# Another order of TensorE's work in the loop over routed expert tiles

## The edit

TensorE's turn i is put in another order. Before, it was output of tile i, row transposes of i+3, first product of i+2, second transposes of i+1. After, it is first product of i+2, row transposes of i+3, second transposes of i+1, output of i. ScalarE's and VectorE's orders follow. In the gate, the transposes get two sets of three PSUM banks in place of one, and run two chunks ahead of the logits instead of one. The sync engine's and GpSimd's programs stay as they were.

```diff
-        pst, psx, psd, psh, pso = ps[:, 0:3, :], ps[:, 0:2, 0:2 * L], ps[:, 2:4, :], ps[:, 4:6, :], ps[:, 6:8, 0:D]
-        psg = [ps[0:P, 3 + i, 0:CT * NEXP] for i in range(2)]
-        psr = [ps[0:P, 5 + a, 0:2 * NEXP] for a in range(len(PARTS))]
+        pst, psx, psd, psh, pso = [ps[:, 0:3, :], ps[:, 3:6, :]], ps[:, 0:2, 0:2 * L], ps[:, 2:4, :], ps[:, 4:6, :], ps[:, 6:8, 0:D]
+        psg = [ps[0:P, 6 + i, 0:CT * NEXP] for i in range(2)]
+        psr = ps[0:P, 7, 0:2 * NEXP]
...
                 turn_in(0)
+                turn_in(1)
                 for a, (lo, hi) in enumerate(PARTS):
                     for c in range(lo // CT, hi // CT):
                         logits(c)
-                        if c + 1 < hi // CT:
-                            turn_in(c + 1)
+                        if c + 2 < hi // CT:
+                            turn_in(c + 2)
                     ranks(a)
-                    if hi < NT:
-                        turn_in(hi // CT)
+                    for c in range(hi // CT, min(hi // CT + 2, CHUNKS)):
+                        turn_in(c)
...
                     for c in range(UNROLL):
+                        hidden((c + 2) % UNROLL, e[c + 2])
+                        rows_in((c + 3) % UNROLL)
+                        turn_hidden((c + 1) % UNROLL)
                         output(c, e[c])
-                        rows_in((c + 3) % UNROLL)
-                        hidden((c + 2) % UNROLL, e[c + 2])
-                        turn_hidden((c + 1) % UNROLL)
                 e = expert_of_tiles(nc, expert, XT - UNROLL, UNROLL, mybir.EngineType.PE)
+                hidden(2, e[2])
+                rows_in(3)
+                turn_hidden(1)
                 output(0, e[0])
-                rows_in(3)
-                hidden(2, e[2])
-                turn_hidden(1)
-                output(1, e[1])
                 hidden(3, e[3])
                 turn_hidden(2)
+                output(1, e[1])
+                turn_hidden(3)
                 output(2, e[2])
-                turn_hidden(3)
                 output(3, e[3])
...
+                relu(0, expert_of_tiles(nc, expert, 0, 1, mybir.EngineType.Activation)[0])
                 with act.Fori(0, XT // UNROLL - 1) as it:
-                    e = expert_of_tiles(nc, expert, it * UNROLL, UNROLL, mybir.EngineType.Activation)
+                    e = expert_of_tiles(nc, expert, it * UNROLL + 1, UNROLL, mybir.EngineType.Activation)
                     for c in range(UNROLL):
-                        relu(c, e[c])
                         rows_T((c + 3) % UNROLL)
+                        relu((c + 1) % UNROLL, e[c])
...
                     for s in range(UNROLL):
+                        keep((s + 2) % UNROLL)
                         finish(s, e[s])
-                        keep((s + 2) % UNROLL)
```

More of the change, by code:

```diff
@@ L1971, in turn_in @@
                     pe.sem_inc(s_h, -1)
-                    turn(nc, h[:, c * CT:(c + 1) * CT, :], S.ident, pst).then_inc(s_t, 1)
+                    turn(nc, h[:, c * CT:(c + 1) * CT, :], S.ident, pst[c % 2]).then_inc(s_t, 1)
                 def logits(c):
@@ L1985, in ranks @@
                     pe.sem_inc(s_count, -1)
-                    nc.tensor.matmul(psr[a][:, 0:NEXP], earlier[0:P, 0:P], counts[:, :], start=True, stop=True)
-                    nc.tensor.matmul(psr[a][:, NEXP:2 * NEXP], S.ones[0:P, 0:P], counts[:, :], start=True, stop=True).then_inc(s_rank, 1)
+                    nc.tensor.matmul(psr[:, 0:NEXP], earlier[0:P, 0:P], counts[:, :], start=True, stop=True)
+                    nc.tensor.matmul(psr[:, NEXP:2 * NEXP], S.ones[0:P, 0:P], counts[:, :], start=True, stop=True).then_inc(s_rank, 1)
                 pe.wait_ge(s_w, 16 * 5)
@@ L2065, in turned_in @@
                     act.sem_inc(s_t, -1)
-                    turned(nc, pst, hT[c % 2]).then_inc(s_hT, 1)
+                    turned(nc, pst[c % 2], hT[c % 2]).then_inc(s_hT, 1)
                 def rows_T(s):
@@ L2093, in _ @@
                     rows_T(s)
+                relu(0, expert_of_tiles(nc, expert, 0, 1, mybir.EngineType.Activation)[0])
                 with act.Fori(0, XT // UNROLL - 1) as it:
-                    e = expert_of_tiles(nc, expert, it * UNROLL, UNROLL, mybir.EngineType.Activation)
+                    e = expert_of_tiles(nc, expert, it * UNROLL + 1, UNROLL, mybir.EngineType.Activation)
                     for c in range(UNROLL):
-                        relu(c, e[c])
                         rows_T((c + 3) % UNROLL)
-                e = expert_of_tiles(nc, expert, XT - UNROLL, UNROLL, mybir.EngineType.Activation)
-                relu(0, e[0])
+                        relu((c + 1) % UNROLL, e[c])
+                e = expert_of_tiles(nc, expert, XT - UNROLL + 1, UNROLL - 1, mybir.EngineType.Activation)
                 rows_T(3)
-                for s in range(1, UNROLL):
-                    relu(s, e[s])
+                relu(1, e[0])
+                relu(2, e[1])
+                relu(3, e[2])
             @block.vector
@@ L2146, in place @@
                     dve.wait_ge(s_rank, a + 1)
-                    link(TS(ntile[:, :], psr[a][:, NEXP:2 * NEXP], 0.5 / L, 0.5 - 0.5 / L, ALU.mult, ALU.add))
+                    link(TS(ntile[:, :], psr[:, NEXP:2 * NEXP], 0.5 / L, 0.5 - 0.5 / L, ALU.mult, ALU.add))
                     link(TS(ntile[:, :], ntile[:, :], MAGIC, MAGIC, ALU.add, ALU.subtract))
@@ L2152, in place @@
                     link(STT(out=adj[:, :], in0=adj[:, :], scalar=2.0 * L, in1=prev[:, :], op0=ALU.mult, op1=ALU.subtract))
-                    link(TT(adj[:, :], adj[:, :], psr[a][:, 0:NEXP], ALU.add))
+                    link(TT(adj[:, :], adj[:, :], psr[:, 0:NEXP], ALU.add))
                     link(TT(run[a][:, :, :], run[a][:, :, :], bc(adj[:, :], 2 * (hi - lo), 2), ALU.add))
@@ L2214, in _ @@
                     for s in range(UNROLL):
+                        keep((s + 2) % UNROLL)
                         finish(s, e[s])
-                        keep((s + 2) % UNROLL)
                 e = expert_of_tiles(nc, expert, XT - UNROLL, UNROLL, mybir.EngineType.DVE)
                 for s in range(UNROLL):
-                    finish(s, e[s])
                     if s < 2:
                         keep(s + 2)
+                    finish(s, e[s])
                 for s in range(UNROLL):
```

## The computation

```python
def _L1_ffn_ref(x, Wg, bg, bias, W1, b1, W2, b2):
    x_flat = x.reshape(-1, D_MODEL)                     # 3125 x 256, normalised
    gate_logits = x_flat @ Wg + bg + bias
    topk_vals, topk_idx = jax.lax.top_k(gate_logits, TOP_K)          # 2 of 8
    topk_w = jax.nn.softmax(topk_vals, axis=-1)
    combine = (jax.nn.one_hot(topk_idx, NUM_EXPERTS, dtype=x.dtype) * topk_w[..., None]).sum(axis=1)
    h = jax.nn.relu(jnp.einsum('td,edh->teh', x_flat, W1) + b1)      # 256 -> 512
    y = jnp.einsum('teh,ehd->ted', h, W2) + b2                       # 512 -> 256
    out = jnp.einsum('ted,te->td', y, combine)
    return out.reshape(x.shape)
```

## Baseline

| what | us |
|---|---|
| median of 3 runs (lowest to highest) | 3522.13 (3521.07 to 3523.5) |
| the profiled execution's own time, its span | 3525.92, 3524.2 |
| busy in the span: PE, DVE, ACT, POOL | 2543.7, 1915.6, 1400.5, 1524.7 |
| first logits of the gate start | 2994.37 |
| VectorE adds the gate's bias to the third chunk's logits | 3015.31 |
| first scatter of rows starts | 3029.31 |
| first row transposes, first output product, start of the last output matmul | 3079.8, 3089.1, 3475.3 |
| one turn of the loop, output product to output product (3273.36 to 3279.47) | 6.11 |
| busy from 3250 to 3300: PE, DVE, ACT | 35.69, 8.94, 12.14 |

### Its profile

How to read it: one execution, slowest core, us unless ns; L and a number is a source line. 1 busy time by engine, 2 the same in 40 slices (tenths; PEclk the granted TensorE clock), 3 DMA queues, 4 the chain that set the end, 5 groups by cost and what they waited for, 6 DMA issues and landing times. The chain is left out here.

```text
span 3524.2 us, 48414 instructions
## 1 busy us (share of the span) xinstructions
PE 2543.7 (72%) x10991; PEld 1906.0 (54%) x10992; DVE 1915.6 (54%) x5268; ACT 1400.5 (40%) x4244; POOL 1524.7 (43%) x1367
## 2 busy tenths in 40 slices
PE   0587777357666773479999983899999997377773
PEld 0443333145555553367777763777777776344442
DVE  9333323179999994422222122899999998311113
ACT  0221111045555551123333321788878775022221
POOL 4057777777777770000000001666666662410122
PEclk9888888679999997679999995999999999599997
DMA  4123333256666663040000003644444442221122
GB/s 136 38 86 116 114 115 116 104 172 182 178 179 182 182 179 91 0 97 1 0 0 0 0 0 125 202 125 125 125 125 125 125 125 55 58 61 43 54 74 84
DMA packets 183455, 343.58 MB, mean 97 GB/s; under 512 B 38028, under 2 KB 128640, under 8 KB 182135
## 3 DMA queue, kind: packets, MB, share of 16 engines
q0 software_dynamic: 79408, 220.16, 21.7%
q1 hardware_dynamic: 103989, 122.75, 10.9%
HBM read 247.00 MB, written 95.69 MB: 97 GB/s over the span
## 5 line engine op out<-in xcount | busy, mean ns | idle before, releaser
L1628 POOL DMA_INDIRECT e_got<-table,e_take x416 | 491.0, 1180 | 904.3 <-DVE e_take L1757 647.8
L784 POOL DMA_INDIRECT e_x<-table,e_rec x416 | 488.8, 1175 | 142.4 <-issue 113.3
L611 POOL DMA_INDIRECT edge_records<-pm_rec,pm_put x392 | 376.2, 960 | 234.6 <-POOLq L609 118.8
L802 PE MATMUL e_pss<-e_msg_a,e_same 128*125 128x256 f32 x832 | 283.8, 426 | 258.1 <-PEq L799 258.1
L802 PEld LDWEIGHTS e_pss<-e_msg_a,e_same 128*125 128x125 f32 x832 | 165.4, 209 | 321.9 <-issue 296.8
L821 ACT ACTIVATE e_prod<-e_x,e_rec 128x64 f32<-128x64 f32 x1248 | 308.9, 334 | 0.0
L1261 ACT ACTIVATE m_hid<-m_psh,m_bn 128x375 f32<-128x375 f32 x320 | 178.6, 608 | 321.7 <-ACTq L1256 321.7
L649 PE MATMUL pm_psw<-pm_M,pm_r 128*128 128x512 f32 x392 | 230.3, 718 | 94.7 <-PEq L646 93.7
L1195 DVE SCALAR_TENSOR_TENSOR x_nodes<-m_pso,m_weights,x_nodes 125x256 f32 (+1 forms) x200 | 82.0, 477 | 374.8 <-DVEq L1191 374.8
L803 PE MATMUL e_pss<-e_msg_b,e_same 128*125 128x256 f32 x832 | 274.0, 414 | 0.0
L1675 PE MATMUL e_pss<-sums,e_same 128*125 128x256 f32 x832 | 253.9, 387 | 2.7 <-PEq L1672 2.7
(11 more groups left out here) (353 smaller groups left out, 5373.1 us busy)
## 6 DMA issues: line engine op xcount, KB each, us to landing
e_rec<-edge_records SPq DMA_DIRECT2D x104, 536.0 KB, 4.3
mw<-in_fW SPq DMA_DIRECT2D x16, 512.0 KB
ro_rows<-rows_by_expert SPq DMA_DIRECT2D x64, 128.0 KB, 2.1
out_by_expert<-ro_y SPq DMA_DIRECT2D x64, 128.0 KB, 1.7
e_x<-table,e_rec POOLq DMA_INDIRECT x416, 3.5
e_got<-table,e_take POOLq DMA_INDIRECT x416, 3.4
rows_by_expert<-sums SPq DMA_DIRECT2D x4, 1600.0 KB, 21.9
edge_records<-pm_rec,pm_put POOLq DMA_INDIRECT x392, 2.4
```

The lines of the kernel that those rows point to most:

```text
L611: pool.indirect_dma_start(S.rec, bass.IndirectOffsetOnAxis(put[e.slot][:, j:j + 1], 0), rec[e.slot][:, j, :], None).then_inc(out[e.slot], 16)
L784: pool.indirect_dma_start(x[e.slot][:, j, :], None, S.table1, bass.IndirectOffsetOnAxis(idx[:, j, D:D + 1], 0)).then_inc(x_in[e.slot], 16)
L802: nc.tensor.matmul(to, same[s][:, j, :], ma[s][:, j, C:C + D], start=True, stop=False)
L1628: pool.indirect_dma_start(got[s][:, j, C:C + T2], None, S.table2, bass.IndirectOffsetOnAxis(take[s][:, j:j + 1], 0)).then_inc(got_in[s], 16)
```

## A guess before measuring

The prediction took a one-turn cycle through output, store and load to bound the loop. Terms of +29 us for 60 turns, -7 at the end, +2 gate and +2 start gave +26 us: 3548 us, range 3526 to 3574.

## Timing with the edit

Slower: a run takes 1.3% more time than it did.

The changed kernel takes 3569.12 us (median of 4 runs, 3567.8 to 3571.13) beside 3522.82 us for the kernel before (median of 4). The ratio is 1.0128, with a 95% interval of 1.0113 to 1.0143: about 46 us slower. The profiled execution took 3571.13 us, its span is 3569.3 us.

A forecast was written before the change was run, and what follows sets the result against it.

The forecast's parts named there:

- The turn of about 6.6 us: Routed loop: a one-turn cycle from output product through store and load to the next output, about 6.6 us against 6.11.
- the wake-up of 0.1 to 0.2 us: Routed loop: the step between a load's landing and the row transposes, counted as about 0.1 to 0.2 us.
- the sum had +29: Routed loop: the longer turn over 60 turns adds 29 us.
- the last three turns: Loop's end: three turns have no load to wait for and lose the ReLU stall, about -7 us.
- the gate: Gate: first logits wait for the second chunk's norm and transposes, so the scatter starts about 2 us later.
- the pipeline's start: Start of the routed loop's pipeline: costs about 2 us more.
- The way to the other side: Routed loop: rows usable 0.7 us sooner give 5.9 us turns, ending near 3506 us; faster by over 0.2%: chance 0.13.

## Looking back

### Why the prediction was right, and which term it lacked

**The main cause.** The kernel became 46 us slower (3522.82 to 3569.12 us) because each row load is issued behind a store that waits for the output product, and the new order put that output directly ahead of the first product and the row transposes that need the load. This closes a cycle of one turn. With the load issued ahead of the store and nothing else altered, the changed kernel took 3397.88 us, with turns of 4.10 us and no wait for the load. The same swap in the old order left the time at 3524.64 us beside 3523.58. So it is the pairing of the two orders, not either one. About half of the 46 us is the longer turn itself, which the prediction counted; the other half is a clock that fell with the new wait, which it did not: with that wait filled by unused products and the clock at 1.00 the kernel took 3546.92 us.

**The turn of about 6.6 us.** The prediction added the steps from one output product to the next: 2.20 to the addition, 0.42 for it, 0.39 and 0.64 to the store's and the load's issue, 2.1 to landing, and about 0.8 for wake-up and transposes. The mechanism was right. One turn at full clock measured 6.53 us by the same steps. No row gives the wake-up of 0.1 to 0.2 us by itself; landing and wake-up together measured 2.17 us. The row transposes, which the rows named for them do not show, took 0.25 us up to the second transposes. With the wait filled with products that nobody reads, which held the clock at 1.00, the first 60 turns took 394.1 us, 6.57 each, beside 368.35 us and 6.14 before: +25.8 us where the sum had +29. That kernel's 3546.92 us lies 1 us from the forecast of 3548, but so close a match is partly luck: its usual turn was shorter than the sum's, and longer turns at the start and beside the gathers made up for it.

**The term that was missing: the clock.** The step that failed is the unspoken assumption that durations from rows at full clock hold for the new loop. TensorE's waits moved to the load and became longer, and the granted clock, 1.00 in the old loop's full stretches, fell to 0.86 to 0.97 over stretches of 50 us. After a wait of 2.08 us an output product took 3.03 us in place of 1.89, and the turn 8.09 us. The Trainium skill, in "TensorE: Matmul & The Clock Gate", section "HAM oscillation — how this bites in real kernels", tells of a loop that waits for DMA in each turn and falls back to the lower level each time. This trace agrees only in part: the loop waits for a load in each turn and the clock falls again and again, but a wait of 2.12 us was followed by a turn at full clock. With the wait filled by unused products and the clock at 1.00, the 60 turns took 394.1 us in place of 420.1, so the clock's cost is 26 us by the traces, and 3569.12 - 3546.92 = 22 us by the medians. Of it, some 18 us lie in eleven turns away from the start and the gathers, which took 7.58 to 8.50 us in place of 6.4 to 6.5. It brought the time from the middle of the forecast to near the upper end of the range, 3574. That it stayed inside is owed to the width of the range, since no term of the sum stood for the clock.

**The gathers and scatters beside the loop.** The sum did not treat them apart from its mean turn. With the clock held at 1.00, six turns beside the gathers took 7.13 to 7.96 us in place of about 6.4, some 7 us in all: their row transposes began 2.9 to 3.7 us after the load's issue, beside 2.2 elsewhere. In the old order no turn grew there, as about 4.3 us lie between a load's issue and its row transposes there. The sum's 6.6 us was above the usual turn of 6.4 to 6.5 and so happened to cover them, which is luck.

**The small terms.** The forecast gave -7 us for the last three turns, and they measured 8.15 us in place of 16.23, so -8.1. It gave +2 us for the gate, and from the second chunk's norm to the first scatter measured 1.85 us more. It gave +2 us for the pipeline's start; from the first row transposes (3079.8 us in both) to the first bias addition it was 13.0 us beside 11.6, so +1.4.

**The way to the other side.** The prediction allowed for rows usable 0.7 us sooner than 2.1 us after the load's issue, which would have given turns of 5.9 us and about 3506 us. The row transposes began 2.17 us after the load's issue in the turn read, so this did not come about.

**What the change was worth.** Taking the ReLUs off TensorE's path did what the order can do: at 4.10 us a turn TensorE is busy in 50.00 of 50 us. That is 3397.88 us, 3.6% less than the kernel before, but only with the load ahead of the store.

### What to carry to other kernels

When work is reordered inside a software pipeline, follow each buffer's full round, through the queues that were not touched: what the refill's issue stands behind, and how much work now lies between that and the first use. A queue that issues in order turns "store, then load" into a dependence of the load on the result, and a shorter distance can make it the period of the loop. Then ask whether the new wait also changes the granted clock: rows read at full clock price the work only as long as it is kept.

### What the runs showed of the hardware that was not expected

The old loop idled 1.78 us in each turn of 6.14 us and its granted clock read 1.00 in every full stretch of 50 us from 3100 to 3450. The new one, away from the gathers, idled mostly 1.5 to 2.2 us in turns of about 6.4 us and fell to the lower level again and again, though not after each such wait. So a small change of the wait, in length and place, came here with a cost of 22 to 26 us. Extra products of about 1.9 us a turn, with results that nobody uses, made the kernel faster, 3546.92 us in place of 3569.12. The runs do not tell which trait of the new turn tips it, the longer wait or where the wait lies between short transposes and products; that was not tried.
